# A four-batch transformer block on eight cores: the output projection in the weighed values' bank, drained by ScalarE, and a second half of each pair with fewer changes of tiling

## The chip, the cores and the metric

The kernel runs on the 8 cores of one Trainium2 chip. Every core runs the same program. The metric is the time on the device in microseconds (us) of the slowest core. A core has TensorE (PE in the profile; its weight loads are shown apart as PEld), VectorE (DVE), ScalarE (ACT), GpSimd (POOL) and SyncE (SP), which here issues the transfers.

## The reference

Two transformer layers over 4 batches of 1024 tokens of 128 channels. Only the first attention matters here:

```
h = layernorm(x)                                   # per token
q, k, v = h @ wq.T, h @ wk.T, h @ wv.T             # 16 heads of 64
q, k = rotary(q), rotary(k)
p = softmax(causal(q @ k.T * 64**-0.5))            # per batch and head, 1024 x 1024
out = (p @ v) over heads, side by side, @ wo.T     # back to 128 channels
x = x + layernorm(out)
```

After it come a gated feed-forward layer over all tokens, a second attention, and a mixture of experts. The change leaves those parts alone.

## The kernel before, in words

**Pairs.** The first attention is done by 32 pairs of heads, `g` = 0 to 31, 8 for each of the 4 batches; pair `g` belongs to batch `g // 8`. A pair works through 8 tiles of 128 keys (`kt`). For each it computes scores (keys by queries, both heads side by side on the two 64-row halves of the array), takes exponentials on ScalarE into one of three buffers `p0`, and weighs the values with them into the bank pair `av`. Below the text calls `scores(g, kt, c)` S, `weigh(g, kt, c)` W, with `c` the half of the queries. From `kt` = 4 on only `c` = 1 is left, because of the causal mask. This is the second half of a pair.

**The row maxima.** The softmax needs each query's largest score first. It is found ahead of time by nine visits (`max_visit`, 0 to 8) that compute scores of queries by keys, which VectorE reduces. Visits 0 to 4 of pair `g + 2` are made in the second half of pair `g`, visits 5 to 8 of pair `g + 1` in the first half. Visits 0, 1 and 3 use the scores' first bank pair (`st`, c = 0), the others the two banks of `ms`. `maxima` turns the result (a transpose), `minus_maxima` on ScalarE negates it, and SyncE carries it to the row that the next pair's first scores add in.

**What else uses `ms`.** Its two banks, `bank[0]` and `bank[1]`, are handed out by `take`: to the query and key projections `project`, the values' projection `values`, the sums of the exponentials `sum_keys`, the transposed tokens `transposed_x`, `maxima`, and the output projection `project_out`. Whoever takes a bank waits until its last reader is done.

**Three tilings.** On TensorE, S and visits are 64 rows by 128 columns (64*128 in the profile), W is 128 by 64, `sum_keys` 128 by 32, `maxima` 128 by 16, and the projections are 128 by 128.

**The output projection.** A batch's first half of tokens is projected at the end of pair 8b + 9, the second at the end of pair 8b + 10 (for b = 0 to 2: pairs 9, 10, 17, 18, 25, 26). At the start of the pair behind it (`half_out`: 10, 11, 18, 19, 26, 27) VectorE takes the layer norm's moments straight from PSUM and writes the centred values to `y` (`attention_out`); `add_attention` scales and adds them at the pair's end. The last batch is done in the same way behind the 32 pairs.

**The next batch's tokens.** In pairs 4, 12 and 20 (`next_tokens`) VectorE takes the moments of 8 token tiles at the start, and normalises them at the end (`batch_tokens`). One pair later they are turned by `transposed_x`.

**VectorE's order.** It is written by hand: `turn` does the rotary embedding of the coming pairs in three steps (multiply from PSUM, shuffle, add), `visits` reduces, `query_low_parts` splits the queries, `scale_out` divides by the sums. POOL adds up the exponentials (`add_keys`), forms differences of keys, and takes the inverse roots (L1183) for which the layer norms wait. ScalarE's order in a pair is in its own `pair`.

## Time and profile before

| | us |
|---|---|
| median of 3 runs | 1602.64 |
| lowest, highest | 1601.55, 1605.56 |
| the profiled execution's own time | 1606.91 |
| its span (slowest core, number 2) | 1605.1 |
| spans of the 8 cores | 1591.7 to 1605.1 |

The span is from the first to the last instruction of a core; the execution's own time holds the launch too. The profile is of the slowest core. A row of the timeline gives start, length, engine, line, operation, what it writes and reads, and how many instructions were merged. Ends of matmuls are modelled, so starts are safer to subtract than ends. The value in brackets is the engine's idle time before the row, and who ended it.

### The profile page before, as it was taken

The page shows a single profiled execution, that of the slowest core. Times are in us where ns is not written, and L with a number is a line of the kernel's source. Part 1 is how long each engine was busy: PE and PEld are TensorE (multiplying, and loading weights), DVE is VectorE, ACT ScalarE, POOL GpSimd, SP SyncE. Part 2 cuts the span into 40 slices and gives each one's busy share as a digit, 9 for nine tenths or more (in the row PEclk, how much of TensorE's full clock was granted, in tenths as well). Part 3 has the DMA queues.
Part 4 walks back from the last instruction along what each step waited for, and adds up shares of the span by engine and source line. Part 5 has one row for each costly group of instructions (what it writes and reads, how often), then busy time and mean ns, then how long its engine had stood idle before and what let it go on. Part 6 is the DMA issues. An engine that isn't in the chain of part 4 may idle for free. (4 is left out here: it accounts for less than half of the span.)

```text
span 1605.1 us, 27838 instructions; the slowest of 8 cores (1591.7 to 1605.1 us)
## 1 busy us (share of the span) xinstructions
PE 1391.6 (87%) x10568; PEld 795.4 (50%) x10568; DVE 1140.8 (71%) x1954; ACT 669.1 (42%) x918; POOL 933.4 (58%) x717
## 2 busy tenths in 40 slices
PE   3699989999989999998899999999687678998296
PEld 2355545556544555554455555455365344555165
DVE  4788878877787888778888877883367867563523
ACT  1145534553344455334345533455211335665032
POOL 2178867886666788666678866788424434330000
PEclk8699999999998999999899999999799778999688
DMA  3001000110000010000001000001030000000000
GB/s 109 4 7 38 20 20 20 29 30 20 20 20 20 20 38 20 20 20 20 20 20 39 20 20 20 20 22 44 27 126 22 1 1 1 1 1 2 0 1 8
DMA packets 19973, 36.38 MB, mean 23 GB/s; under 512 B 3904, under 2 KB 13824, under 8 KB 19456
## 3 DMA queue, kind: packets, MB, share of 16 engines
q1 hardware_dynamic: 19840, 34.59, 7.5%
q8 instruction: 85, 1.39, 0.4%
q14 instruction: 48, 0.39, 0.1%
HBM read 33.50 MB, written 0.52 MB: 21 GB/s over the span
## 5 line engine op out<-in xcount | busy, mean ns | idle before, releaser
L1213 POOL TENSOR_TENSOR area<-area 128x640 f32<-128x640 f32 (+5 forms) x256 | 335.6, 1337 | 7.9 <-ACT area L996 7.9
L996 ACT ACTIVATE area<-st 128x1024 f32<-128x1024 f32 (+3 forms) x256 | 200.3, 809 | 232.0 <-PE st L536 157.6
L536 PE MATMUL st<-ops 64*128 64x512 f32 (+3 forms) x2304 | 280.5, 362 | 5.3 <-ACT p_more L996 2.6
L1439 DVE TENSOR_REDUCE mxs<-ms 128x2 f32<-128x1024 f32 (+3 forms) x283 | 237.1, 866 | 42.4 <-PE ms L503 36.6
L536 PEld LDWEIGHTS st<-ops 64*128 64x128 f32 x2304 | 193.6, 188 | 144.9 <-issue 105.9
L1335 DVE TENSOR_TENSOR extra<-ms,area 128x1024 f32<-128x1024 f32 x128 | 153.6, 1220 | 88.2 <-PE ms L474 88.2
L560 PE MATMUL av<-area 128*64 128x512 f32 (+3 forms) x1024 | 203.1, 503 | 2.5 <-ACT area L996 2.5
L1183 POOL TENSOR_TENSOR rstd<-var,neghalf 128x8 f32<-128x8 f32 (+3 forms) x34 | 49.7, 1462 | 256.8 <-DVE var L1352 256.7
L1213 POOL TENSOR_TENSOR area<-area,p_more 128x768 f32<-128x768 f32 (+3 forms) x128 | 171.8, 1363 | 5.7 <-ACT p_more L996 5.6
L1439 DVE TENSOR_REDUCE mxs<-st 128x2 f32<-128x1024 f32 (+2 forms) x101 | 120.9, 1201 | 58.8 <-PE st L503 53.9
L474 PE MATMUL ms<-xT,w 128*128 128x512 f32 x256 | 147.6, 685 | 3.7 <-ACT xT L943 1.7
L943 ACT ACTIVATE ops<-area 128x1024 fp32r<-128x1024 f32 x96 | 101.4, 1056 | 114.6 <-DVE area L1335 91.8
L996 ACT ACTIVATE p_more<-st 128x1024 f32<-128x1024 f32 (+2 forms) x128 | 100.0, 808 | 114.0 <-PE st L536 76.4
L495 PE MATMUL ms<-ops 64*128 64x512 f32 (+1 forms) x566 | 112.1, 409 | 30.2 <-DVE y L1465 7.6
L1335 DVE TENSOR_TENSOR area<-extra 128x512 f32<-128x512 f32 x128 | 129.8, 1017 | 4.2
L943 ACT ACTIVATE area<-ms 128x512 f32<-128x512 f32 (+1 forms) x100 | 59.4, 595 | 161.8 <-PE ms L574 112.0
L1634 DVE TENSOR_REDUCE mxs<-ms 128x1 f32<-128x512 f32 x128 | 85.4, 688 | 34.7 <-PE ms L777 34.5
L1206 POOL COPY area<-area 128x128 f32<-128x128 f32 x42 | 12.7, 303 | 166.0 <-ACT area L943 154.2
L560 PE MATMUL av<-p_more,area 128*64 128x512 f32 (+3 forms) x512 | 101.3, 503 | 0.0
L1403 DVE STREAM_SHUFFLE extra<-extra 128x512 f32<-128x512 f32 x128 | 93.8, 736 | 0.0
L1287 POOL TENSOR_TENSOR parts<-parts,area 128x512 fp32r<-128x512 f32 x32 | 41.1, 1289 | 86.4 <-ACT area L1072 86.0
L474 PEld LDWEIGHTS ms<-xT,w 128*128 128x128 f32 x256 | 44.4, 204 | 84.4 <-issue 54.5
(180 smaller groups left out, 2418.7 us busy)
## 6 DMA issues: line engine op xcount, KB each, us to landing
area<-inverse SPq DMA_DIRECT2D x64, 256.0 KB, 3.9
area<-wmoe SPq DMA_DIRECT2D x8, 514.0 KB, 11.3
w<-wl SPq DMA_DIRECT2D x32, 128.0 KB, 2.1
w<-wl SPq DMA_DIRECT2D x32, 64.0 KB, 1.9
rows<-area SPq DMA_DIRECT2D x128, 2.0 KB
area<-late SPq DMA_DIRECT2D x1, 1622.5 KB, 8.6
x_all<-x_in SPq DMA_DIRECT2D x1, 1536.0 KB, 13.9
area<-rope SPq DMA_DIRECT2D x1, 1024.0 KB, 10.0
```

The costliest lines, as they stand in the source:

```text
L474: nc.tensor.matmul(take(j % 2), w0[:, kind, :], xT[:, batch_of(g) % 2, c * CH:(c + 1) * CH], start=True, stop=True).then_inc(full_dve, 1)
L495: last[h] = nc.tensor.matmul(to[:, h, off:off + width], QH[u][r, i * P:(i + 1) * P], KH[g % 2][r, c * CH:c * CH + width], start=True, stop ...
L536: last[h] = nc.tensor.matmul(st_pair[c][:, h, a - c * CH:CH], k[r], q[r, a:z], start=(kt == 0 and n == 0), stop=(n == len(products) - 1), ...
L560: mm = nc.tensor.matmul(av[h * C0:(h + 1) * C0, a:z], v0[:, g % 2, kt, h * C0:(h + 1) * C0], p0[(TILES * g + kt) % SPARE][:, h, a:z], star ...
L943: return nc.scalar.activation(dst, src, ACT.Copy)
L996: nc.scalar.activation(p0[(TILES * g + kt) % SPARE][:, :, a:z], st_pair[c][:, :, a - c * CH:CH], ACT.Exp, scale=SCALE0).then_inc(exps, 1)
L1183: nc.gpsimd.tensor_tensor(rstd[:, 0:n], var[:, 0:n], neghalf[:].broadcast_to([P, n]), ALU.pow).then_inc(rstd_ready, 1)
L1213: done = nc.gpsimd.tensor_tensor(total[:, cols], total[:, cols], this[:, cols], ALU.add)
L1335: return nc.vector.tensor_tensor(dst, a, b, op)
L1403: nc.vector.stream_shuffle(turned[:, j % 2, 1], turned[:, j % 2, 1], SWAP).then_inc(dve_own, own.up())
L1439: last = nc.vector.tensor_reduce(columns[:, c if i >= 4 else 2, :, i], source[:, :, off:off + width], AX.X, ALU.max)
L1634: nc.vector.tensor_reduce(mx[:, c, column:column + 1], source, AX.X, ALU.max).then_inc(m_free, 1)
```

## The change

- In the second half of a pair the order on TensorE is written out: `maxima` comes right behind `values`, W of tiles 4 and 5 stand together, and so do W of tiles 6 and 7, behind the next pair's first scores.
- `maxima` writes to `half1[0]`, the first bank of `av`, and no longer to a bank of `ms`.
- `project_out` of the first three batches writes to `half1[0]` too. ScalarE copies it to `y` (`drain_out`), behind the next pair's first two exponentials. The next pair's first W waits for that copy.
- VectorE takes the moments from `y` in SBUF (`drained_moments`), behind `query_low_parts` instead of at the pair's start, and `add_drained` normalises in place and adds. The next batch's moments move to the same place. The last steps of both, `add_drained` and `batch_tokens`, now stand ahead of `turn(g + 3)`.
- POOL's inverse roots for both move from `kt` 2 to `kt` 6.

```diff
--- before.py
+++ after.py
@@ -71,11 +71,9 @@
           [(6, 1, 3 * P), (4, 1, P)], [(5, 1, 2 * P), (1, 0, 2 * P)], [(2, 0, 3 * P), (0, 0, P)]]
 EARLY_VISITS = 5
-VISITS_BEFORE = {4: (0,), 5: (1,), 6: (3,)}
-VISITS_BEHIND = {0: (5,), 1: (6,), 2: (7,), 3: (8,), 5: (2,), 6: (4,)}
 ON_SCORES = (0, 1, 3)
-VALUES_AT, TURN_MAXIMA, TURN_X = 4, 4, 2
+VALUES_AT, TURN_X = 4, 2
 TURN_ORDER = [(0, 0), (0, 1), (1, 0), (1, 1), (2, 0), (2, 1), (0, 2), (0, 3), (1, 2), (1, 3), (2, 2), (2, 3)]
 KEYS_IN_STEP = {0: 2, 1: 3}
@@ -506,9 +505,11 @@
                     last[h].then_inc(max_full[h], 1)
             def maxima(g):
-                to = take(0, by=(rows_ready, g + 1))
+
+                if g > 0:
+                    pe.wait_ge(av_free, 2 * g - 1)
                 pe.wait_ge(mx_ready, g + 1)
-                nc.tensor.transpose(to[0:2 * TILES, 0:P], mxs[:, g % 2, 2, :], at["ident"]).then_inc(full_act, 1)
+                nc.tensor.transpose(half1[0][0:2 * TILES, 0:P], mxs[:, g % 2, 2, :], at["ident"]).then_inc(full_act, 1)
             def scores(g, kt, c):
@@ -555,6 +556,8 @@
                         pe.wait_ge(values_ready, 2 * (g + 1))
                     if g > 0:
                         pe.wait_ge(av_free, 2 * (g - 1) + c + 1)
+                    if c == 0 and g > PAIRS and g % PAIRS in (2, 3):
+                        pe.wait_ge(out_drained, 2 * (batch_of(g) - 1) + g % PAIRS - 1)
                 last = kt == z // P - 1
                 for h in range(2):
                     mm = nc.tensor.matmul(av[h * C0:(h + 1) * C0, a:z], v0[:, g % 2, kt, h * C0:(h + 1) * C0],
@@ -579,7 +582,13 @@
                 if half == 0:
                     pe.wait_ge(scaled, PAIRS * (b + 1))
-                to = take(0)
+                if b < B - 1:
+
+                    pe.wait_ge(av_free, 2 * (PAIRS * (b + 1) + half + 1) + 1)
+                    pe.wait_ge(rows_ready, PAIRS * (b + 1) + half + 3)
+                    to = half1[0]
+                else:
+                    to = take(0)
                 for p in range(PAIRS):
                     slot = (PAIRS * b + p) % SLOTS
                     for i in range(4):
@@ -587,7 +596,7 @@
                         mm = nc.tensor.matmul(to[:, i * P:(i + 1) * P], outT[:, slot, k * P:(k + 1) * P],
                                               at["wo0"][:, p * D:(p + 1) * D], start=(p == 0 and i == 0),
                                               stop=(p == PAIRS - 1), skip_group_check=True)
-                mm.then_inc(full_dve, 1)
+                mm.then_inc(full_act if b < B - 1 else full_dve, 1)
             def visits(g, numbers):
                 if g < ALL:
@@ -595,19 +604,11 @@
                         max_visit(g, n)
             def pair(g):
-                for kt in range(TILES):
-                    if kt == TILES - 1 and g + 1 < ALL:
-                        for c in (1, 0):
-                            scores(g + 1, 0, c)
-                    visits(g + 2, VISITS_BEFORE.get(kt, ()))
-                    if kt + 1 < TILES:
-                        for c in ((1, 0) if kt + 1 < 4 else (1,)):
-                            scores(g, kt + 1, c)
-                    for n in VISITS_BEHIND.get(kt, ()):
-                        visits(g + (1 if n >= EARLY_VISITS else 2), (n,))
-                    if kt == VALUES_AT and g + 1 < ALL:
-                        values(g + 1)
-                    for c in range(kt // 4, CHUNKS):
+                for kt in range(4):
+                    for c in ((1, 0) if kt + 1 < 4 else (1,)):
+                        scores(g, kt + 1, c)
+                    visits(g + 1, (EARLY_VISITS + kt,))
+                    for c in range(CHUNKS):
                         weigh(g, kt, c)
                     if kt == 0 and g > 0:
                         sum_keys(g - 1)
@@ -615,8 +616,25 @@
                         project(g + 2, KEYS_IN_STEP[kt])
                     if kt == TURN_X and g % PAIRS == PAIRS - 3 and batch_of(g) + 1 < B:
                         transposed_x(batch_of(g) + 1)
-                    if kt == TURN_MAXIMA and g + 1 < ALL:
-                        maxima(g + 1)
+
+                visits(g + 2, (0,))
+                scores(g, 5, 1)
+                if g + 1 < ALL:
+                    values(g + 1)
+                    maxima(g + 1)
+                visits(g + 2, (1,))
+                scores(g, 6, 1)
+                visits(g + 2, (2,))
+                for kt in (4, 5):
+                    weigh(g, kt, 1)
+                visits(g + 2, (3,))
+                scores(g, 7, 1)
+                visits(g + 2, (4,))
+                if g + 1 < ALL:
+                    for c in (1, 0):
+                        scores(g + 1, 0, c)
+                for kt in (6, 7):
+                    weigh(g, kt, 1)
                 if g + 3 < ALL:
                     for j in range(CHUNKS):
                         project(g + 3, j)
@@ -964,7 +982,7 @@
                 act.wait_ge(full_act, full.next())
                 if g > 0:
                     act.wait_ge(rows0_loaded, 2 * DMAS * g)
-                nc.scalar.mul(mrows[0:2 * TILES, :], bank[0][0:2 * TILES, 0:P], -1.0).then_inc(rows_ready, 1)
+                nc.scalar.mul(mrows[0:2 * TILES, :], half1[0][0:2 * TILES, 0:P], -1.0).then_inc(rows_ready, 1)
             def drain_sums(g):
                 act.wait_ge(full_act, full.next())
@@ -976,6 +994,12 @@
                 for half in range(2):
                     act.wait_ge(full_act, full.next())
                     copy(xT[:, b % 2, half * CH:(half + 1) * CH], bank[half]).then_inc(xT_ready, 1)
+
+            def drain_out(b, half):
+                act.wait_ge(full_act, full.next())
+                if b > 0:
+                    act.wait_ge(attended, 2 * (b - 1) + half + 1)
+                copy(y[:, 4 * half:4 * half + 4, :].rearrange("p n d -> p (n d)"), half1[0]).then_inc(out_drained, 1)
             def drain_av(g, c):
                 act.wait_ge(av_full, 2 * g + c + 1)
@@ -1001,6 +1025,8 @@
                     exponentials(g, kt, c)
                     if (kt, c) == (0, 0) and g > 0:
                         drain_av(g - 1, 1)
+                    if (kt, c) == (0, 0) and g > PAIRS and g % PAIRS in (2, 3):
+                        drain_out(batch_of(g) - 1, g % PAIRS - 2)
                     if (kt, c) == (1, 0) and g > 0:
                         drain_sums(g - 1)
                     if (kt, c) == (1, 0) and g + 2 < ALL:
@@ -1234,7 +1260,7 @@
                 key_low_parts(g)
             for g in range(ALL):
                 for kt in range(1, TILES):
-                    if kt == 2 and (g > PAIRS and g % PAIRS in (2, 3) or g % PAIRS == PAIRS - 4 and batch_of(g) + 1 < B):
+                    if kt == 6 and (g > PAIRS and g % PAIRS in (2, 3) or g % PAIRS == PAIRS - 4 and batch_of(g) + 1 < B):
                         inverse_roots()
                     if kt == 6 and g + 2 < ALL:
@@ -1475,6 +1501,22 @@
                 last.then_inc(attended, 1)
                 dve.wait_ge(attended, 2 * b + half + 1)
+            def drained_moments(b, half):
+
+                dve.wait_ge(out_drained, 2 * b + half + 1)
+                moments(4, lambda i: y[:, 4 * half + i, :])
+
+            def add_drained(b, half):
+                dve.wait_ge(rstd_ready, rstd_done.next())
+                for i in range(4):
+                    tile = y[:, 4 * half + i, :]
+                    last = nc.vector.tensor_scalar(tile, tile, mv[:, i, 0:1], rstd[:, i:i + 1], ALU.subtract, ALU.mult)
+                settle(last)
+                first = b * TILES + 4 * half
+                x = x_all[:, first:first + 4, :]
+                tt(x, x, y[:, 4 * half:4 * half + 4, :], ALU.add).then_inc(attended, 1)
+                dve.wait_ge(attended, 2 * b + half + 1)
+
             def batch_tokens(b, known=False):
                 normalise(TILES, lambda i: x_all[:, b * TILES + i, :], lambda i: y[:, i, :], normal, known)
@@ -1496,10 +1538,6 @@
                 half_out = g > PAIRS and g % PAIRS in (2, 3)
                 next_tokens = g % PAIRS == PAIRS - 4 and batch_of(g) + 1 < B
                 turn(g + 2, (1, 0), (2, 0))
-                if half_out:
-                    attention_out(g % PAIRS - 2)
-                if next_tokens:
-                    moments(TILES, lambda i: x_all[:, (batch_of(g) + 1) * TILES + i, :])
                 visits(g + 1, 5)
                 turn(g + 2, (1, 1), (2, 1), (0, 2), (1, 2))
                 visits(g + 1, 6)
@@ -1512,14 +1550,18 @@
                 visits(g + 2, 0)
                 if g + 2 < ALL:
                     query_low_parts(g + 2)
+                if half_out:
+                    drained_moments(batch_of(g) - 1, g % PAIRS - 2)
+                if next_tokens:
+                    moments(TILES, lambda i: x_all[:, (batch_of(g) + 1) * TILES + i, :])
                 visits(g + 2, 1, 2, 3, 4)
                 if g > 0:
                     scale_out(g - 1)
-                turn(g + 3, (0, 0), (0, 1))
                 if half_out:
-                    add_attention(batch_of(g) - 1, g % PAIRS - 2)
+                    add_drained(batch_of(g) - 1, g % PAIRS - 2)
                 if next_tokens:
                     batch_tokens(batch_of(g) + 1, known=True)
+                turn(g + 3, (0, 0), (0, 1))
             read, gates = Tally(ms_dve), Tally(sg_ready)
```

TensorE in the second half of pair 9, before. L536 with the masks L541 and L544 are S, L495 visits with the masks L500 and L503, L482 `values`, L511 `maxima`, L560 W, L474 `project`:

```order
771 L482 MATMUL ms<-w,xT 128x128 x8
772 L560 MATMUL av<-area 64x512 x2
773 L511 MATMUL ms<-cst,mxs 16x128
774 L495 MATMUL st<-ops 128x512 x2
...
780 L495 MATMUL ms<-ops 128x512 x2
781 L560 MATMUL av<-p_more,area 64x384 x2
782 L495 MATMUL st<-ops 128x512 x2
...
786 L495 MATMUL ms<-ops 128x512 x2
787 L560 MATMUL av<-area 64x256 x2
788 L536 MATMUL st<-ops 128x512 x6
...
793 L544 MATMUL st<-mask_ops 128x128 x2
794 L560 MATMUL av<-area 64x128 x2
```

The same place after the change, where the lines are L481 `values`, L512 `maxima`, L494 visits, L537 to L545 S, and L563 W:

```order
771 L481 MATMUL ms<-w,xT 128x128 x8
772 L512 MATMUL av<-cst,mxs 16x128
773 L494 MATMUL st<-ops 128x512 x2
...
779 L494 MATMUL ms<-ops 128x512 x2
780 L563 MATMUL av<-area 64x512 x2
781 L563 MATMUL av<-p_more,area 64x384 x2
782 L494 MATMUL st<-ops 128x512 x2
...
786 L494 MATMUL ms<-ops 128x512 x2
787 L537 MATMUL st<-ops 128x512 x6
...
792 L545 MATMUL st<-mask_ops 128x128 x2
793 L563 MATMUL av<-area 64x256 x2
794 L563 MATMUL av<-area 64x128 x2
```

The four groups of W have become two, and visit 4 (row 786) is now followed at once by the next pair's first scores (row 787).

VectorE around the start of pair 10, before: the projections' first multiplications (L1335, row 274), then the layer norm's moments and centring from PSUM (rows 277 to 280), then visit 5:

```order
274 L1335 TENSOR_TENSOR extra<-ms,area 128x1024 x2
275 L1403 STREAM_SHUFFLE extra<-extra 128x512
276 L1335 TENSOR_TENSOR area<-extra 128x512
277 L1346 BN_STATS stats<-ms 128x6 x4
278 L1350 BN_AGGR mv<-stats 128x2 x4
279 L1352 TENSOR_SCALAR var<-mv 128x4
280 L1465 TENSOR_SCALAR y<-ms,mv 128x128 x4
281 L1439 TENSOR_REDUCE mxs<-ms 128x2
```

The second half of pair 10 on VectorE after the change, from visit 0 (row 291) and the queries' low parts (row 292) to the multiplications of pair 13 (row 303):

```order
291 L1465 TENSOR_REDUCE mxs<-st 128x2
292 L1361 TENSOR_TENSOR ops<-area,ops 128x1024
293 L1372 BN_STATS stats<-y 128x6 x4
294 L1376 BN_AGGR mv<-stats 128x2 x4
295 L1378 TENSOR_SCALAR var<-mv 128x4
296 L1465 TENSOR_REDUCE mxs<-st 128x2
...
300 L1361 TENSOR_TENSOR area<-area 128x1024
301 L1513 TENSOR_SCALAR y<-y,mv,rstd 128x128 x4
302 L1361 TENSOR_TENSOR x_all<-x_all,y 128x512
303 L1361 TENSOR_TENSOR extra<-ms,area 128x1024 x2
```

The moments have moved from ahead of visit 5 to between visits 0 and 1, and read `y`; the normalising has moved ahead of the multiplications.

## Rows read from the trace of the kernel before

**Rows 1.** Cores: span and mean granted clock of TensorE.

```profile
core 1: 1603.6 us, clock 0.940
core 2: 1605.1 us, clock 0.936
```

**Rows 2.** Stretches: from:to, length, busy time by engine, granted clock, DMA.

```profile
582.34:612.93 30.59, 29.98 (x246) 16.16 (x247) 25.34 (x33) 15.39 (x21) 25.41 (x19) 1.00 0.09 26
205.23:240.99 35.76, 32.81 (x245) 17.14 (x246) 28.25 (x41) 15.39 (x21) 26.53 (x20) 0.92 0.08 22
365.00:405.70 40.70, 38.48 (x316) 23.47 (x312) 29.52 (x49) 15.39 (x21) 25.38 (x19) 1.00 0.07 19
110.60:1142.20 1031.60, 970.33 (x7854) 539.49 (x7854) 806.05 (x1128) 468.49 (x644) 785.41 (x593) 0.98 0.09 24
```

**Rows 3.** Waits of TensorE in the 32 pairs: total us, times, longest.

```profile
PE ms L574 <- DVE mxs L1439: 18.4, 7, 3.8
PE ms L495 <- DVE y L1465: 7.6, 6, 1.6
PE st L495 <- ACT ops L943: 4.4, 7, 1.7
PE ms L587 <- DVE extra L1335: 3.0, 6, 0.6
```

**Rows 4.** Timeline of TensorE: where one tiling gives way to another.

```profile
403.83 1.94 PE L560 MATMUL av<-p_more,area 128*64 128x512 f32 x8
405.70 1.06 PE L574 MATMUL ms<-area,ones 128*32 128x512 f32 x8
...
598.67 1.08 PE L560 MATMUL av<-area 128*64 128x512 f32 x4
599.68 0.28 PE L511 MATMUL ms<-cst,mxs 128*16 128x128 f32 x1
...
604.13 0.97 PE L536 MATMUL st<-ops 64*128 64x512 f32 x6
604.94 0.40 PE L536 MATMUL st<-ops,ones_row 64*128 64x512 f32 x2
605.17 0.86 PE L536 MATMUL st<-ops 64*128 64x512 f32 x6
605.88 0.40 PE L536 MATMUL st<-ops,ones_row 64*128 64x512 f32 x2
```

**Rows 5.** Timeline of TensorE and ScalarE: scores, masks and the exponential behind.

```profile
420.42 0.79 PE L536 MATMUL st<-ops 64*128 64x384 f32 x6 [0.42 <-ACT area L996]
...
602.37 0.45 PE L536 MATMUL st<-ops 64*128 64x128 f32 x6
602.70 0.23 PE L544 MATMUL st<-mask_ops 64*128 64x128 bf16 x2
603.03 0.38 ACT L996 ACTIVATE area<-st 128x256 f32<-128x256 f32 x1 [1.30 <-PE st L544]
603.12 0.49 PE L495 MATMUL ms<-ops 64*128 64x512 f32 x2 [0.20 <-DVE mxs L1439]
603.55 0.65 PE L560 MATMUL av<-area 128*64 128x256 f32 x4
```

**Rows 6.** Timeline of VectorE: moments, tokens, low parts, reduction of visit 1.

```profile
200.95 1.64 DVE L1346 BATCH_NORM_STATS2 stats<-x_all 128x6 f32<-128x128 f32 x8
203.86 1.23 DVE L1439 TENSOR_REDUCE mxs<-ms 128x2 f32<-128x1024 f32 x1
236.14 2.13 DVE L1360 TENSOR_SCALAR y<-x_all,mv,rstd 128x128 f32<-128x128 f32 x8
...
597.44 1.28 DVE L1335 TENSOR_TENSOR ops<-area,ops 128x1024 fp32r<-128x1024 f32 x1
600.62 1.23 DVE L1439 TENSOR_REDUCE mxs<-st 128x2 f32<-128x1024 f32 x1 [1.91 <-PE st L503]
607.84 2.35 DVE L1335 TENSOR_TENSOR extra<-ms,area 128x1024 f32<-128x1024 f32 x2 [1.31 <-PE ms L474]
```

More of the change, by code:

```diff
@@ L294, in block_program @@
         inv_ready, scaled, attended = sem("inv_ready"), sem("scaled"), sem("attended")
+        out_drained = sem("out_drained")
         ms_dve, ms_act, ms_free, sg_ready = sem("ms_dve"), sem("ms_act"), sem("ms_free"), sem("sg_ready")
```

## The prediction

> **What bounds the kernel now.** I read the spans of the cores first, then TensorE's busy time by stretches, its waits, and last the timelines of one pair on each engine. The 32 pairs of the first attention take 1031.6 of the 1605.1 us, and the change touches nothing else. A pair with nothing special in it takes 30.59 us, of which TensorE is busy 29.98, VectorE 25.3 and POOL 25.4, at a granted clock of 1.00 [rows 2]. So TensorE is the bound, and in such a pair only its own work or a wait of its own counts. Other pairs are longer. Pair 4's stretch takes 35.76 us at a clock of 0.92. TensorE's waits in the 32 pairs [rows 3] name the causes: the sums' products wait for VectorE's reductions, 18.4 us in 7 places; visit 5 waits until VectorE has centred the output projection, 7.6 us in 6 places; visit 0 waits for ScalarE's high parts of the keys, 4.4 us in 7; the output projection waits until its bank is free, 3.0 us in 6. All but a small rest of these stand in or right behind pairs in which VectorE has layer norm work at the start.
>
> The sum is made against the profiled execution, 1606.9 us. The median of the runs is 1602.6, 4.3 less, and I carry the difference over.
>
> **1. Fewer changes of tiling.** Eight W matmuls in one stretch take 405.70 - 403.83 = 1.87 us up to the next tiling, four alone take 599.68 - 598.67 = 1.01 [rows 4]. Two stretches of four would take 2.02, so an own stretch costs W 0.15 us. On the other side, the first six score matmuls behind a change take 604.94 - 604.13 = 0.81 us and the same six without one 605.88 - 605.17 = 0.71 [rows 4]. So 0.10 us of weight load is not hidden there. I split W's 0.15 into 0.10 of draining and 0.05 for weights of 64 columns, half of 128, and take 0.10 of draining for every change (an estimate from these rows). The order shows ten changes in a second half before and seven after. Gone are: values to W (0.15) and W to maxima (0.10), for one values to maxima (0.10); rows to W (0.15); W to rows (0.20). That is 0.50 us a pair.
>
> The page "TensorE: Matmul & The Clock Gate" of the Trainium skill (step by step, the drain) lets the last column take some 128 cycles to reach the edge, 0.053 us at 2.4 GHz, where the rows above give about 0.10. By the page's figure a pair would gain some 0.14 us less, 4 us in all. I go by the rows.
>
> **2. A wait goes, another comes.** Before, scores 7 start at 602.37 and their last mask at 602.70. Visit 4 behind them waits for VectorE and starts at 603.12, and W 6 follows at 603.55, 1.18 us after scores 7 [rows 5]. Without a wait it would be 0.33 to the mask, 0.10 weights, 0.23 for two matmuls of 512 (605.17 - 604.94 [rows 4]) and 0.10 draining: 0.77. So this wait costs 0.41. In the new order visit 2 is ahead of W 4 and W 5, some 2.4 us before visit 4, and VectorE needs 1.13 to 1.23 a visit, so the wait goes. But now the next pair's first scores stand right behind visit 4, and they overwrite the bank that scores 7 filled. ScalarE starts its exponential 603.03 - 602.70 = 0.33 behind the mask and takes 0.38 [rows 5]. For the release I take 0.05, an estimate: a tenth of the 0.33 would be too quick, and the 0.33 itself holds the matmul's own run. That is 0.76 behind the mask, where 0.33 would do: 0.43 of waiting, and 0.10 for weights that cannot be loaded ahead. Net: 0.50 + 0.41 - 0.53 = 0.38 us a pair, in 30 pairs (31 and 30 lack parts): **-11.4 us**. If the new wait were hidden it would be 0.91, if the draining were small and the wait 0.3 longer, nothing. Those are the ends.
>
> **3. The output projection in its own bank.** It no longer asks for a bank that VectorE still multiplies from: **-3.0** [rows 3]. Visit 5 behind it no longer waits for the centring: **-7.6**. New is that the first W waits for ScalarE's copy. Its bounds: no less than the 0.38 of an exponential over 256 elements a row [rows 5], no more than the 1.28 that VectorE takes for 1024 [rows 6]; it lies nearer the lower end, and I take 0.7 with 0.3 to its start. ScalarE is busy only half of a pair [rows 2]. Between the projection's end and that W stand two groups of scores (0.94 and 0.71 [rows 4]) and visit 5, about 2 us. I cost it at nothing. If that cover were gone it would be 1.0 in 6 pairs, 6 us.
>
> **4. VectorE's moments.** At the pair's start VectorE is what comes late: it delays visit 5's reduction, and later the keys' rotation, so visit 0's wait. Moments of 8 tiles take 203.86 - 200.95 = 2.9 us [rows 6], those of 4 tiles about half and, in the old form, a centring besides. Without them the first half of these pairs looks like an ordinary one, and visit 0's waits of 4.4 go. So does the wait of the scores behind, 0.42 [rows 5] in 7 places, 2.9. Together **-7.3**.
>
> What do they cost where they go? VectorE is idle 1.91 us before visit 1's reduction at 600.62 [rows 6]. The change brings visit 1 forward by about 1.0 (W 4 is no longer ahead of it), which leaves 0.9 of cover. The 4 tiles' 1.5 us make that reduction 0.6 late, and nobody asks for it until visit 3, some 2.5 us after visit 1. The 8 tiles' 2.9 us end at 598.7 + 2.9 = 601.6, the reduction at 602.8, where visit 3 wants its bank at 601.9: 0.9 us, 1.0 with weights, in 3 pairs.
>
> At the pair's end, normalising 8 tiles (2.13 us [rows 6]) now stands ahead of the multiplications. VectorE was idle there for 1.31 us before 607.84 [rows 6], but the delay of 1.0 just named does not shorten its own chain, which has been held up by the moments too: of the 1.31 some 0.4 is left, and the multiplications end 1.3 to 1.7 us later. They free the banks for visit 5: I take 1.3 in 3 pairs. For the 4 tiles it is 4 x 0.27 plus an addition of 512 columns, half of 1.28 [rows 6], 1.8 with the settling: 0.8 late in the 3 pairs (11, 19, 27) that have no output projection behind them to cover it. New waits: 3 x 2.3 + 3 x 0.8 = 9.3. The waits of the sums' products were 18.4 (7 places, the longest 3.8: behind the moments at the start of pairs 4, 12 and 20, behind the tokens one pair later, and behind add_attention before pair 28) and go whole, since VectorE's chain from scale_out to visit 5 is no longer than TensorE's. 18.4 - 9.3 = **-9.1**.
>
> **5. The clock.** At 0.98 over 1031.6 us, core 2 loses about 20 us to TensorE's lower clock [rows 2]: the stretch of pair 4 has 0.92, the ordinary one 1.00. The fall comes with stretches in which TensorE had just waited up to 3.8 us at a time [rows 3]. The stretch of pair 9 holds such a wait of 1.2, the kind that reaches 1.6 at most, and stayed at 1.00 [rows 2]. The new waits are 1.0 and 1.3, so I take the clock to stay at 2.4 GHz. Core 1, only 1.5 us shorter, has a clock 0.004 higher over 1604 us, that is 6 us less to regain [rows 1]. It sets the end then: **-14**.
>
> **Sum.** 11.4 + 3.0 + 7.6 + 7.3 + 9.1 + 14 = 52.4 us. From 1606.9 that is 1554.5 for a profiled execution, and 1550 for the median.
>
> **Rivals.** A measurement of this kernel tells about 0.3%, 5 us, from no change.
>
> A: the waits go as above, but the clock still falls at pairs 4, 12, 20, where two new waits of 1.0 and 1.3 stand 12 us apart. For it speaks that a fall needs no single long wait in any row; against it the wait behind the projection that brought none. 14 us stay: 1564. Chance 0.15.
>
> B: the exponential of scores 7 does not hold up the next pair's scores, since the modelled ends misplace it. 0.53 x 30 = 16 us more gain: 1534. Chance 0.11.
>
> C: ordinary pairs gain nothing, the draining being shorter and the new wait longer than taken. 11.4 us stay: 1561. Chance 0.11.
>
> D, slower: ScalarE stands between scores 7 and the next pair's exponentials with the high differences of the keys, which POOL has to form first, and POOL now has the inverse roots ahead of them. Each microsecond that POOL is late beyond its slack then holds up the next pair's scores. For it speaks that POOL is busy 25.4 of 30.6 us [rows 2]; against it that this leaves 5.2 free, and that the roots stand in 9 pairs of 32. It decides from the point at which every one of 30 pairs loses 52 / 30 = 1.7 us to it, so with POOL's work in each longer by 5.2 + 1.7 = 6.9. At twice that loss the time would be 1655. Chance 0.03.
>
> E: the gains of 3 to 5 come back as waits in the second halves, because VectorE has as much to do as before and only its place changes, and ordinary pairs do not gain: no change, 1600. Against it: VectorE is idle 5 of 30.6 us in an ordinary pair [rows 2]. Chance 0.02.
>
> My forecast has the rest, 0.58, with a range of its own of 1541 to 1559. The whole range is 1533 to 1569, from B to A with some of C. Faster has all but D and E, 0.95; same 0.02; slower 0.03.
>
> **What the changed kernel's profile would show.** Ordinary pairs 30.2 us from sums to sums at a clock of 1.00 (steps 1 and 2). The next pair's first scores wait about 0.4 us for the exponential of scores 7, visit 4 for nobody. No wait for the centring behind the output projection, and no wait of the projection for its bank; no wait of the first W for ScalarE's copy (3). Visit 0 waits for ScalarE nowhere; visit 3 waits about 0.9 in pairs 4, 12, 20, and visit 5 about 1.3 in 5, 13, 21 and 0.9 in 12, 20, 28 (4). The waits of the sums' products go from 18.4 to near nothing. The clock over the 32 pairs is 0.99 to 1.00 on all cores (5). I would be wrong above all if the clock still falls (A), or if the wait for the exponential of scores 7 is not 0.4.

## The result: 1578 us, half of the gain forecast

The changed kernel takes 1577.97 us (1576.56 to 1579.45), a ratio of 0.9842 [0.9823, 0.9862] to the one before. It is faster by 1.6%, some 25 us (24.7 between the medians), where 52 were forecast, and it lies outside the range of 1533 to 1569. All times here are medians of fast executions; some executions of any of these kernels are slower, with a lower clock on the cores of one or both halves of the chip (one of the kernel before took 1707). The profiled execution took 1577.4, with a span of 1575.5.

Stretches of the changed kernel, in the columns of [rows 2]: an ordinary pair, pair 9, pair 4, pairs 10, 11 and 12, each from sums to sums, and last the 32 pairs. (The first window is 0.05 too long: the sums of ordinary pairs start 30.15 us apart.)

```profile
600.20:630.40 30.20, 29.40 (x248) 16.34 (x249) 25.34 (x33) 15.05 (x21) 25.46 (x19) 1.00 0.10 26
360.52:397.26 36.74, 36.25 (x309) 23.46 (x309) 25.67 (x33) 15.64 (x22) 25.44 (x19) 1.00 0.08 21
201.01:238.07 37.06, 31.52 (x245) 16.83 (x245) 34.11 (x59) 15.05 (x21) 27.07 (x20) 0.93 0.09 21
397.26:434.25 36.99, 36.33 (x311) 23.60 (x310) 32.32 (x47) 15.64 (x22) 26.99 (x20) 1.00 0.08 21
434.25:470.73 36.48, 31.76 (x248) 16.94 (x246) 33.14 (x48) 15.05 (x21) 27.01 (x20) 0.92 0.08 22
470.73:508.14 37.41, 31.90 (x248) 16.94 (x246) 32.90 (x57) 15.05 (x21) 27.05 (x20) 0.91 0.07 21
110.50:1115.00 1004.50, 948.90 (x7854) 542.53 (x7854) 809.64 (x1110) 462.96 (x650) 791.88 (x593) 0.98 0.09 24
```

The 32 pairs went from 1031.6 us [rows 2] to 1004.5, 27.1 of the 29.6 us between the two spans. The stretch of an ordinary pair is shorter by 0.4. Pair 10 took 40.9 before (from the sums at 405.70 [rows 4] to the next at 446.59) and takes 37.0. But pair 4 is longer, 37.06 for 35.76 [rows 2], and its clock, 0.93, has hardly risen. The mean clock of the 32 pairs is still 0.98.

TensorE's waits in the 32 pairs, in the columns of [rows 3]:

```profile
PE ms L494 <- DVE extra L1361: 26.8, 22, 4.3
PE st L537 <- ACT area L1020: 6.3, 15, 1.0
PE st L494 <- DVE mxs L1465: 4.5, 9, 1.1
```

All four waits of [rows 3] are gone. The sums' products wait for no reduction any more (18.4), nothing waits for a centring (7.6), and so on. In their place one is new that matters: visit 5 waits for VectorE's multiplications, 26.8 us in all. Of these, 24.3 stand in six places: pairs 5, 12, 13, 20, 21 and 28 wait 3.92, 3.98, 3.89, 4.27, 3.90 and 4.29. The forecast had six waits in these places too, of 1.3 and 0.8, together 6.3.

Here is VectorE before pair 13's visit 5, in its timeline (start, length, then the instruction; what stands in brackets is idle time and its releaser):

```profile
494.99 1.36 DVE L1361 TENSOR_TENSOR area<-area 128x1024 f32<-128x1024 f32 x1
496.27 4.93 DVE L1386 TENSOR_SCALAR y<-x_all,mv,rstd 128x128 f32<-128x128 f32 x8
501.13 2.34 DVE L1361 TENSOR_TENSOR extra<-ms,area 128x1024 f32<-128x1024 f32 x2
```

POOL over the same time:

```profile
494.53 3.23 POOL L1239 TENSOR_TENSOR area<-area 128x256 f32<-128x256 f32 x4
497.73 2.37 POOL L1222 TENSOR_TENSOR ops<-area,ops 128x1024 fp32r<-128x1024 f32 x1
```

And TensorE's visit 5 with the W matmuls behind it:

```profile
503.62 0.80 PE L494 MATMUL ms<-ops 64*128 64x512 f32 x2 [3.89 <-DVE extra L1361]
```

Normalising 8 tiles takes 4.93 us. I had priced it at 2.13 [rows 6]. The eight do not slow down alike, as the durations of single instructions show (least, median and greatest, in ns). First these eight in the changed kernel, then the eight of [rows 6] in the kernel before:

```profile
L1386 DVE TENSOR_SCALAR y<-x_all,mv,rstd x8: 333/416/2409, 496.3 to 500.9; 128x128 f32<-128x128 f32 x8
```

```profile
L1360 DVE TENSOR_SCALAR y<-x_all,mv,rstd x8: 336/339/342, 236.1 to 237.9; 128x128 f32<-128x128 f32 x8
```

One of the eight takes 2.41 us instead of 0.34. It starts at 497.77, 0.04 behind POOL's low parts of the keys (497.73, 2.37 us), and ends at 500.18, 0.08 behind them. The four after it, with POOL idle, take 0.34 each. In the row of before, POOL's low parts had run from 232.78 to 235.14 and were over when the normalising began at 236.14:

```profile
232.78 2.36 POOL L1196 TENSOR_TENSOR ops<-area,ops 128x1024 fp32r<-128x1024 f32 x1
```

The duration that I took from that row was one with POOL idle.

The addition of `add_drained` has the same trouble. Its 512 columns take 2.74 to 2.77 us in all six places, always beside POOL's low parts:

```profile
460.90 2.77 DVE L1361 TENSOR_TENSOR x_all<-x_all,y 128x512 f32<-128x512 f32 x1
```

```profile
460.74 2.39 POOL L1222 TENSOR_TENSOR ops<-area,ops 128x1024 fp32r<-128x1024 f32 x1
```

The Trainium skill, in "SBUF — State Buffer", section "SBUF: two separate sides", states a rule for this: VectorE and GpSimd share a pair of SBUF ports, which an instruction of VectorE that uses both ports, or that reads two operands from SBUF while GpSimd reads SBUF too, holds against GpSimd, or finds held, for a whole instruction; the other waits. The trace agrees: 2.41 us against the 2.37 of POOL's instruction, and the multiplications that have one operand in PSUM (`extra<-ms,area`) take 1.21 to 1.23 us each with POOL busy or not. I had not weighed this rule, and it speaks against step 4.

### The profile page after: what moved, and what is told of

The parts are those of the page before. It is cut to its first block, busy times and chain, and to the rows that moved or that the text cites. A ratio compares the mean times of both kernels' runs of the same rounds, so it can differ in the third digit from the quotient of the medians.

```text
span 1575.5 us, 27832 instructions; the slowest of 8 cores (1569.4 to 1575.5 us)
## 1 busy us (share of the span) xinstructions
PE 1361.4 (86%) x10568; PEld 794.9 (50%) x10568; DVE 1144.2 (73%) x1936; ACT 663.1 (42%) x924; POOL 939.8 (60%) x717
## 4 chain that ended last, share of the span: by engine, by line
PE 68%; DVE 18%; issue 7%; ACT 3%; POOL 3%; DMA 1%; SPq 0%; DVEq 0%; POOLq 0%; ACTq 0%
PE av L563 16%; PE st L537 13%; PE ms L473 6%; PE ms L494 5%; PE ms L481 4%; DVE mxs L1465 3%; PE av L596 3%; DVE extra L1361 3%; DVE area L1386 2%; PE st L494 2%; DVE area L1361 2%; PE ms L577 2%; PE ms L795 2%; PE st L904 2%; PE av L914 2%
## 5 line engine op out<-in xcount | busy, mean ns | idle before, releaser
L1239 POOL TENSOR_TENSOR area<-area 128x640 f32<-128x640 f32 (+5 forms) x256 | 342.6, 1366 | 1.7 <-ACT area L1020 1.7
L537 PE MATMUL st<-ops 64*128 64x512 f32 (+3 forms) x2304 | 276.1, 357 | 10.5 <-ACT area L1020 6.9
L537 PEld LDWEIGHTS st<-ops 64*128 64x128 f32 x2304 | 195.1, 185 | 133.7 <-issue 100.4
L563 PE MATMUL av<-area 128*64 128x512 f32 (+3 forms) x1024 | 204.0, 513 | 2.2 <-ACT area L1020 2.2
L1239 POOL TENSOR_TENSOR area<-area,p_more 128x768 f32<-128x768 f32 (+3 forms) x128 | 176.0, 1395 | 0.7 <-ACT p_more L1020 0.7
L494 PE MATMUL ms<-ops 64*128 64x512 f32 (+1 forms) x566 | 113.1, 413 | 40.8 <-DVE extra L1361 27.6
L473 PE MATMUL ms<-xT,w 128*128 128x512 f32 x256 | 140.8, 656 | 3.6 <-ACT xT L961 1.7
L1361 DVE TENSOR_TENSOR area<-extra 128x512 f32<-128x512 f32 x128 | 112.6, 882 | 4.2
L563 PE MATMUL av<-p_more,area 128*64 128x512 f32 (+3 forms) x512 | 103.7, 513 | 0.0
L563 PEld LDWEIGHTS av<-area 128*64 128x64 f32 x1024 | 61.7, 138 | 56.5 <-issue 37.7
```

Source lines behind the costliest of these rows:

```text
L473: nc.tensor.matmul(take(j % 2), w0[:, kind, :], xT[:, batch_of(g) % 2, c * CH:(c + 1) * CH], start=True, stop=True).then_inc(full_dve, 1)
L494: last[h] = nc.tensor.matmul(to[:, h, off:off + width], QH[u][r, i * P:(i + 1) * P], KH[g % 2][r, c * CH:c * CH + width], start=True, stop ...
L537: last[h] = nc.tensor.matmul(st_pair[c][:, h, a - c * CH:CH], k[r], q[r, a:z], start=(kt == 0 and n == 0), stop=(n == len(products) - 1), ...
L563: mm = nc.tensor.matmul(av[h * C0:(h + 1) * C0, a:z], v0[:, g % 2, kt, h * C0:(h + 1) * C0], p0[(TILES * g + kt) % SPARE][:, h, a:z], star ...
L1239: done = nc.gpsimd.tensor_tensor(total[:, cols], total[:, cols], this[:, cols], ALU.add)
L1361: return nc.vector.tensor_tensor(dst, a, b, op)
```

## Theories, and what was run

**P (held):** VectorE's normalising and adding, with all operands in SBUF, are held until POOL's instruction in progress ends. So normalising and adding cost 2.5 to 3 us more where the change puts them, visit 5 waits, and these waits, not the moving as such, bring the lower clock of step 5.

**O (order):** only the place counts. Whatever stands ahead of the multiplications makes visit 5 late, with or without POOL.

Each kernel was timed in turn with the kernel before on its chip (1604.45 us for e1 to e4, 1602.43 for e5 to e7):

| kernel | us | ratio [95%] | pair 12, sums to sums |
|---|---|---|---|
| changed kernel | 1577.97 | 0.9842 [0.9823, 0.9862] | 37.4, clock 0.91 |
| e1_turn_first | 1569.43 | 0.9786 [0.9769, 0.9802] | 35.3, 0.95 |
| e2_pool_holds | 1560.7 | 0.9734 [0.9719, 0.9748] | 34.5, 0.95 |
| e3_scores7_first | 1577.92 | 0.9848 [0.9822, 0.9873] | 37.4, 0.91 |
| e4_tiling_only | 1590.12 | 0.9917 [0.9897, 0.9936] | 35.3, 0.93 |
| e5_drain_only | 1592.14 | 0.9934 [0.9919, 0.9949] | 37.6, 0.91 |
| e6_act_norm | 1549.92 | 0.9670 [0.9654, 0.9686] | 31.5, 1.00 |
| e7_act_norm_split | 1555.34 | 0.9704 [0.9689, 0.9718] | 35.5, 0.92 |

### e1_turn_first: the multiplications ahead again

```diff
+                turn(g + 3, (0, 0), (0, 1))
                 if half_out:
                     add_drained(batch_of(g) - 1, g % PAIRS - 2)
                 if next_tokens:
                     batch_tokens(batch_of(g) + 1, known=True)
-                turn(g + 3, (0, 0), (0, 1))
```

> The changed kernel, with the multiplications of the coming pair ahead of add_drained and batch_tokens again, as before the change. Both theories let visit 5's waits of 3.9 to 4.3 us fall to the ordinary 0.13. Theory P (VectorE's normalising is long because POOL's instruction under way holds it up): here batch_tokens falls into POOL's idle time and takes 2.1 us again instead of 4.9, but in the half_out pairs the addition still meets POOL's low parts, so the sums' products wait about 2.2 us behind pairs 4, 12, 20 and 2.5 to 3 behind 11, 19, 27: 15 us of waiting for 24, and about 1565 us. Theory O (only the order counts, its length is its own): batch_tokens takes 4.9 us here too, the sums wait about as long as visit 5 did, and the time stays at 1575 to 1580.

Measured: 1569.43 us. Visit 5 waits only 0.13 to 0.16 in the six places, and the sums' products wait again:

```profile
PE ms L577 <- DVE mxs L1465: 16.0, 6, 3.0
PE ms L494 <- DVE extra L1361: 6.7, 26, 0.9
```

The wait has only moved. It is 2.4 behind the tokens and 2.7 to 3.0 behind `add_drained`. So the order decides who waits, and moving the work back only trades a wait of 3.9 at visit 5 for one of 2.4 behind it. The eight tiles of pair 4 took 2.39 us here, for 4.93 in the changed kernel: POOL's low parts (225.50 to 227.89) now ran beside the multiplications from PSUM, which took 1.22 each as ever, and held only the first tile, for 0.59. The addition of `add_drained` took 0.69 in all six places, where I had expected it to meet POOL's low parts again; the sums waited 2.7 to 3.0 there all the same. So the place costs something without POOL too. In pair 12 the clock was 0.95. The time came out 4 us above what I expected, and well under O's 1575 to 1580.

### e2_pool_holds: POOL keeps its low parts back

In nine pairs POOL waits with the keys' low parts until VectorE has normalised or added.

```diff
+                if g > PAIRS and g % PAIRS in (2, 3):
+                    pool.wait_ge(attended, 2 * (batch_of(g) - 1) + g % PAIRS - 1)
+                if g % PAIRS == PAIRS - 4 and batch_of(g) + 1 < B:
+                    pool.wait_ge(xn_ready, batch_of(g) + 2)
```

> The changed kernel, in which POOL, in the nine pairs with half_out or next_tokens, waits with the keys' low parts (its instruction of 2.37 us) until VectorE has finished add_drained or batch_tokens. Theory P: batch_tokens falls from 4.9 to about 2.7 us (it still meets the last sums of exponentials), the addition from 2.8 to under 1, visit 5's waits from 3.9 to 4.3 to between 1.5 and 2.2, and the time from 1578 to 1555 to 1566, by what the clock gives back. Theory O: batch_tokens stays at 4.9 us, visit 5 waits 3.9, and the time is 1578 or some more.

This kernel leaves VectorE's order as it is, so O expects nothing of it, or a loss from POOL's waiting. It gains 17 us on the changed kernel. VectorE in pair 12 of this kernel:

```profile
487.12 2.85 DVE L1390 TENSOR_SCALAR y<-x_all,mv,rstd 128x128 f32<-128x128 f32 x8
489.90 2.34 DVE L1365 TENSOR_TENSOR extra<-ms,area 128x1024 f32<-128x1024 f32 x2
```

POOL and TensorE of this kernel, there:

```profile
490.06 2.36 POOL L1222 TENSOR_TENSOR ops<-area,ops 128x1024 fp32r<-128x1024 f32 x1 [1.44 <-DVE y L1390]
...
492.39 0.49 PE L494 MATMUL ms<-ops 64*128 64x512 f32 x2 [1.81 <-DVE extra L1365]
```

The eight tiles take 2.85 us instead of 4.93 (what is above 2.13 comes from POOL's small additions, which run on; the five tiles behind them take 0.33 each), and visit 5 waits 1.8 to 2.2. The addition takes 0.69, for 2.74 to 2.77. P is right and O falls as the account of the 4 us. But the six waits still sum to 11.8 where I had forecast 6.3, so POOL's low parts are the larger part of the miss and not all of it: the small additions of POOL stay, and beside them the four projected tiles take 2.27 us for the 1.08 that I took. The clock tells something besides, in these stretches of pairs 4, 11 and 12:

```profile
199.29:233.81 34.52, 31.06 (x246) 16.79 (x246) 32.08 (x59) 15.04 (x21) 27.10 (x20) 0.95 0.09 23
429.45:461.92 32.47, 29.69 (x247) 16.59 (x246) 29.90 (x47) 15.04 (x21) 27.04 (x20) 1.00 0.09 25
461.92:496.46 34.54, 31.11 (x245) 16.79 (x245) 32.03 (x59) 15.05 (x21) 27.09 (x20) 0.95 0.09 23
```

Pair 11's stretch ends in a wait of 1.92, at pair 12's visit 5, and keeps its clock. Those of pairs 4 and 12 end in shorter ones, 1.84 and 1.81, and lose some, and these have waits of 1.15 and 0.34 before, at visits 3 and 4. That resembles rival A's case. But the two waits of 2.2 (pairs 20 and 28), which have none above 0.34 before them, brought the clock down to 0.50 as well; of the six, pair 12's 1.92 alone did not. What decides it, these runs do not settle.

### e3_scores7_first: the wait for the exponential of scores 7

Scores 7 ahead of visit 3, so that their exponential is further ahead of the bank's next use.

```diff
-                visits(g + 2, (3,))
                 scores(g, 7, 1)
+                visits(g + 2, (3,))
                 visits(g + 2, (4,))
```

> The changed kernel with scores 7 ahead of visit 3 instead of behind it. My account says that the next pair's first scores wait 0.36 us, and reload their weights for 0.1, for the exponential of scores 7: with visit 3 between them that wait falls under 0.1 and an ordinary pair from 30.15 to about 29.75, 12 us in all, 1566. The rival: the scores of c = 0 then wait for visit 3's reduction, which is 0.3 us later, and the pair stays at 30.1, 1578.

Measured: 1577.92 us, no change, and my expectation is refuted. The wait of the next pair's first scores did go, from 0.36 to about 0.1. But an ordinary pair takes 30.15 us as before. TensorE and VectorE at the end of such a pair of e3, whose sums start at 600.76 and 630.91:

```profile
621.27 1.23 DVE L1465 TENSOR_REDUCE mxs<-st 128x2 f32<-128x1024 f32 x1 [0.98 <-PE st L494]
621.49 0.97 PE L537 MATMUL st<-ops 64*128 64x512 f32 x6
...
622.64 0.96 PE L537 MATMUL st<-ops 64*128 64x512 f32 x6
```

The first group of scores starts 20.73 us behind the pair's sums, 0.23 earlier than in the changed kernel (621.20 - 600.24). The second is only 0.09 earlier (622.64 - 600.76 against 622.21 - 600.24), and by the next sums nothing is left. The second group's bank is that of visit 3, which this kernel issues later: VectorE's reduction of it ends at 622.50. One release takes the place of the other; that accounts for 0.14 of the 0.23, and the last 0.09 I did not trace. So removing this wait alone is worth nothing here.

### e4_tiling_only and e5_drain_only: the change in two parts

e4 takes the kernel before and gives TensorE the new second half (and the maxima's bank that goes with it), nothing else:

```diff
-                for kt in range(TILES):
...
+                visits(g + 2, (2,))
+                for kt in (4, 5):
+                    weigh(g, kt, 1)
+                visits(g + 2, (3,))
+                scores(g, 7, 1)
+                visits(g + 2, (4,))
```

> The kernel before with the new order of the second half of a pair and the maxima in the first bank of av, but with the output projection in ms, its centring from PSUM and all of VectorE's and POOL's order as before. If the ordinary pair's 0.43 us is all from the order: 30.15 in an ordinary pair, special pairs as before, 1588 to 1592. If it took the projection's move too: 30.4 or more and 1598 or more.

Measured: 1590.12 us, 14.3 less than before. An ordinary pair in its row, and TensorE's waits in the special ones as they were in [rows 3]:

```profile
574.99:605.14 30.15, 29.38 (x245) 16.29 (x246) 25.31 (x33) 15.04 (x21) 25.47 (x19) 1.00 0.10 26
```

```profile
PE ms L575 <- DVE mxs L1449: 18.5, 7, 3.9
...
PE ms L495 <- DVE y L1475: 7.6, 6, 1.6
```

e5 is the changed kernel with TensorE's old second half:

```diff
+                for kt in range(TILES):
+                    if kt == TILES - 1 and g + 1 < ALL:
+                        for c in (1, 0):
+                            scores(g + 1, 0, c)
+                    visits(g + 2, VISITS_BEFORE.get(kt, ()))
...
-                visits(g + 2, (2,))
-                for kt in (4, 5):
-                    weigh(g, kt, 1)
```

> The changed kernel with the old order of a pair's second half on TensorE, so only the output projection's bank, ScalarE's copy and the new places of VectorE's and POOL's work. If the parts add up: ordinary pairs at 30.58 us, the projection's pairs without waits, visit 5 waiting about 4 us in six places (or a little less, since visit 1 comes 1 us later and the moments have more cover), the clock as low as in the changed kernel: 1590 to 1594. If VectorE's moments were cover-limited by the new order (rival), visit 3 or 4 no longer waits in pairs 4, 12, 20 and the time is 1586 or less.

Measured: 1592.14 us, 10.3 less than before. An ordinary pair takes 30.59 us (575.38 to 605.97). Visit 5's wait is there as in the changed kernel, 2.0 us in pair 5 and 3.6 to 4.0 in the other five places, and the stretch of pair 11 has the low clock:

```profile
PE ms L496 <- DVE extra L1354: 23.8, 22, 4.0
```

```profile
438.36:474.84 36.48, 32.05 (x248) 16.59 (x246) 33.16 (x48) 15.16 (x21) 27.00 (x20) 0.92 0.08 22
```

The two parts give 14.3 and 10.3, together 24.6, as much as the whole change (24.7). They are nearly independent. Tiling gave what steps 1 and 2 said. Steps 3 to 5 were forecast at 3.0 + 7.6 + 7.3 + 9.1 + 14 = 41.0 and gave 10.3.

### e6_act_norm: normalising on ScalarE

If P is right, the cure is an engine that does not meet POOL there. ScalarE is busy 15 us of a pair. It normalises as scale x + shift, where POOL forms the shift from the negated mean; VectorE keeps the moments and the addition. In pairs 4, 12 and 20 the multiplications then come right behind scale_out; in the six others only the addition still stands ahead of them.

```diff
+            def normalised(source, first, n, offset=0):
+                for i in range(n):
+                    k = offset + i
+                    last = nc.scalar.activation(y[:, first + i, :], source(i), ACT.Identity, scale=rstd[:, k:k + 1],
+                                                bias=shift[:, k:k + 1])
...
-                    batch_tokens(batch_of(g) + 1, known=True)
+                    rstd_done.next()
+                    normal.up()
```

> The changed kernel with the normalising of both kinds (4 projected tiles in six pairs, 8 token tiles in three) on ScalarE, as one Identity with scale and bias for a tile; POOL makes the bias behind the roots, VectorE keeps the moments and the addition. Theory P and theory O both take 4.9 and about 2.5 us off VectorE ahead of the multiplications. Visit 5's waits go from 3.9 to 4.3 to under 0.5 us everywhere, if the addition meets only short instructions of POOL; the clock then stays at 1.00 but for the waits of 1.1 and 0.3 in pairs 4, 12, 20; 24 us of waits and 18 to 20 of clock: 1535 to 1540. If VectorE's chain were late for another reason, the waits would stay over 2 us and the time over 1560.

Measured: 1549.92 us, 28 less than the changed kernel and the best of all. Stretches of pairs 4, 11 and 12, and the 32 pairs:

```profile
201.34:232.81 31.47, 29.52 (x245) 16.44 (x246) 28.55 (x51) 17.98 (x29) 27.30 (x21) 1.00 0.10 25
...
428.58:460.90 32.32, 29.88 (x248) 16.49 (x247) 29.75 (x44) 16.45 (x25) 27.07 (x21) 1.00 0.09 25
460.90:492.36 31.46, 29.52 (x245) 16.45 (x246) 28.51 (x51) 17.98 (x29) 27.28 (x21) 1.00 0.10 25
...
110.80:1085.00 974.20, 935.60 (x7854) 541.72 (x7854) 793.47 (x1071) 481.09 (x699) 790.01 (x602) 1.00 0.10 25
```

ScalarE's normalising, beside the multiplications of pair 5 on VectorE:

```profile
227.70 2.36 DVE L1387 TENSOR_TENSOR extra<-ms,area 128x1024 f32<-128x1024 f32 x2 [0.72 <-PE ms L476]
...
228.47 1.65 ACT L1012 ACTIVATE y<-x_all,shift,rstd 128x128 f32<-128x128 f32 x4
```

POOL's low parts (228.35, 2.40 us) run through both, and neither is longer for it: a tile takes ScalarE 0.48 us, 480 to 502 ns in all 48. Visit 5 waits no more than 0.7 anywhere. The clock is 1.00 in the row of the 32 pairs, and pairs 4 and 12, which took 37 us, take 31.5. The waits of visits 3 and 4 in pairs 4, 12 and 20 (1.2 and 0.34) are still there and brought no fall. My expectation of the time missed by 10 us. Behind the last pair's sums e6 takes 469 us (1079.84 to 1549.3), where the changed kernel takes 462 (1113.1 to 1575.5). In that part a matmul waits 6.3 us for VectorE, where it waited 2.2 in the changed kernel. The trace shows what makes VectorE late there: a multiplication in SBUF of the last pair, which took 1.63 us in the changed kernel, takes 7.84 here, beside a row of POOL's additions.

```profile
1073.02 7.84 DVE L1387 TENSOR_TENSOR area<-area 128x1024 f32<-128x1024 f32 x1 [6.58 <-DMA area<-inverse]
1073.17 4.44 POOL L1262 TENSOR_TENSOR area<-area 128x512 f32<-128x512 f32 x4
...
1078.89 0.90 POOL L1262 TENSOR_TENSOR area<-area 128x128 f32<-128x128 f32 x2
```

POOL's eight additions follow each other without a gap up to 1079.79, and VectorE's instruction ends 1.07 behind the last. So it was held through all eight, and not only until the one in progress ended: P as I worded it is too mild where POOL has a queue of work. In e7 a multiplication at the same place took 5.59 us in this way, and on core 2 of e6 it took 7.72; on other cores of e6 it took 1.25 to 2.4.

### e7_act_norm_split: the next batch's moments in two fours

```diff
-                    moments(TILES, lambda i: x_all[:, (batch_of(g) + 1) * TILES + i, :], negated=True)
+                    moments(4, lambda i: x_all[:, (batch_of(g) + 1) * TILES + i, :], negated=True)
...
+                if next_tokens:
+                    moments(4, lambda i: x_all[:, (batch_of(g) + 1) * TILES + i, :], negated=True, at=4)
```

> As the kernel with the normalising on ScalarE, but the moments of the next batch's 8 token tiles in two halves, four where they stand and four behind visit 4. Visit 3's wait of 1.15 us and visit 4's of 0.34 in pairs 4, 12 and 20 shrink to the 0.18 and 0.34 of the half_out pairs; the second four lie in VectorE's idle time ahead of the multiplications, and visit 5 waits 0.1 to 0.5 longer. 2 to 4 us less than the kernel without the split, about 1534.

Measured: 1555.34 us, 5 more than e6, where less was expected. The wait of visit 3 went to 0.24 as meant in pairs 4 and 12 (in pair 20 it stayed at 1.18). But in these two pairs the second four moments push VectorE's scale_out, a multiplication with both operands in SBUF, under POOL's low parts. VectorE and POOL of this kernel in pair 4, then visit 5 of pair 5:

```profile
224.21 3.48 DVE L1394 TENSOR_TENSOR area<-area 128x1024 f32<-128x1024 f32 x1
224.23 2.38 POOL L1253 TENSOR_TENSOR ops<-area,ops 128x1024 fp32r<-128x1024 f32 x1
...
230.11 0.80 PE L497 MATMUL ms<-ops 64*128 64x512 f32 x2 [3.27 <-DVE extra L1394]
```

3.48 us for what takes 1.36 in the changed kernel (above), and a wait of 3.3 behind it. In pair 20 POOL's low parts met a small operation of the moments instead (0.38 us became 2.34), and visit 5 waited 1.08. An unplanned second case of P, with another operation.

## Why the forecast was wrong

**Steps 1 and 2, tiling and the two waits: right** in their sum; the prices of the single changes of tiling were not measured apart. An ordinary pair went from 30.59 to 30.15, 0.44 less, for 0.38. The wait for the exponential of scores 7 is there, as the rows show that end such a pair of the changed kernel:

```profile
620.67 0.38 ACT L1020 ACTIVATE area<-st 128x256 f32<-128x256 f32 x1 [2.15 <-PE st L545]
621.20 0.96 PE L537 MATMUL st<-ops 64*128 64x512 f32 x6 [0.36 <-ACT area L1020]
```

0.36 for the 0.43 that I took, and that is most of the 0.06. There is some luck in it: the scores start 0.15 behind the exponential's end (621.05), where I took 0.05, and visit 4 ahead of them covers 0.48 (620.36 to 620.84), where I took 0.33. Alone (e4) these steps gave 14.3 us for 11.4. Rival B falls, since the wait is there, and C, since ordinary pairs gain.

By the drain in "TensorE: Matmul & The Clock Gate" of the Trainium skill, 128 cycles, the estimate for the pair would have been 0.24 (0.38 - 0.14). The trace has 0.44, so the rows' 0.10 was the nearer price.

**Step 3, the projection's bank: right.** No wait for the centring, none for the bank, and none of W for the copy stands in pairs 9 and 10 or behind them, and pair 10 took 3.9 us less. ScalarE's copy takes 0.60 us, for 0.7.

**Step 4: failed, above all in one term.** The waits that it lets go did go: 18.4 at the sums, visit 0's 4.4 and the waits of the scores behind it. The wait of visit 3 came as said, 1.15 for 1.0, though with smaller ones beside it that I had not costed: 0.34 at visit 4 in all nine pairs, and 0.18 at visit 3 in the six with the projected tiles. Together the waits of visits 3 and 4 are 7.6 us (4.5 + 3.1), for 3.0. The term that failed is "visit 5: I take 1.3 in 3 pairs ... 0.8 late in the 3 pairs". It measured 3.9 to 4.3 in each, 24.3 us for 6.3. The failure is in the durations that it rests on, 2.13 for eight tiles and 4 x 0.27 with half of 1.28 for the additions. They came from a row where POOL had just finished, while the new place has POOL's low parts beside it. Measured in the new place: 4.93 for the eight, and for the additions 2.26 for four tiles (458.61 to 460.87) with 2.77 behind. e2 and e6 show that this is the cause: take POOL's low parts away from there, and the wait falls to 1.8 to 2.2; take VectorE's normalising away, and it falls to at most 0.7.

The trace of before did hold the warning. The same VectorE operation, 512 columns from SBUF to SBUF, had these durations in its 32 pairs:

```profile
L1335 DVE TENSOR_TENSOR area<-extra x115: 680/693/3422, 111.1 to 1077.5; 128x512 f32<-128x512 f32 x115
L1335 DVE TENSOR_TENSOR extra<-ms,area x114: 1207/1224/1227, 112.7 to 1074.0; 128x1024 f32<-128x1024 f32 x114
```

From 0.68 to 3.42 us with both operands in SBUF, and never more than 1.23 with one in PSUM. I had used only means of such groups.

**Step 5, the clock: failed, as a consequence.** It rested on "the new waits are 1.0 and 1.3". With waits of 3.9 to 4.3 the clock fell as it did before the change. TensorE around the wait of pair 5 in the changed kernel:

```profile
228.00:230.00 2.00, 1.63 (x17) 1.15 (x16) 2.00 (x1) 0.89 (x1) 2.00 (x1) 1.00 0.00 0
230.00:233.40 3.40, 0.00 (x0) 0.00 (x0) 3.40 (x9) 0.84 (x2) 0.04 (x1) 0.87 0.00 0
233.40:236.00 2.60, 2.45 (x10) 1.05 (x12) 2.50 (x6) 0.00 (x0) 0.00 (x0) 0.50 0.00 0
```

TensorE is idle for 3.4 us, then works at 0.50, which is 1.2 GHz. Behind pair 13's visit 5 W's eight matmuls took 3.68 us behind such a wait, for 1.87 [rows 4] at the full clock. A mean of 0.98 over 1004.5 us is again some 20 us lost. e6 shows what the clock and the waits are worth together, with TensorE's work the same: 1004.5 to 974.2, 30 us. Of these, 13 are in TensorE's busy time (948.90 to 935.60), which is the clock's part: the size of step 5, 14 us, was right, and its condition was not met.

So of the 52.4 forecast, 18 stayed in visit 5's waits (24.3 - 6.3), 14 in the clock and 4.6 in the waits of visits 3 and 4 (7.6 - 3.0), 37 together, and 28 are missing (1578 for 1550). Of the 9 of the other sign, 1.8 are what ordinary pairs gave more (0.06 x 30); the rest is not settled. Rival A had the clock falling, but for two waits of 1.0 and 1.3, and at 1564; e6, with these waits of 1.2 and 0.34 but none of 4, keeps its clock. None of the cases that I gave has the one that came.

e6 takes 1550, which is the number forecast. That does not make the forecast right, and the agreement is luck: in e6 VectorE does no normalising at all, visit 5 waits less than I took (4.0 us over all pairs), and the part behind the pairs takes 7 us more.

## What to carry to other kernels

Before an operation's duration is carried to another place, look at its least and greatest durations and at what POOL does there. Here VectorE's additions, multiplications and normalising with all operands in SBUF cost the remainder of POOL's instruction on top, or of several that followed without a gap, while work with an operand in PSUM, or on ScalarE, did not. And a wait of TensorE that grows from 1 us to 4 is paid more than once, because the half clock behind it comes on top: price the wait first, and the clock by it.

## What was not expected of the hardware

- VectorE's normalising, additions and multiplications within SBUF wait for POOL's instruction in progress: 0.34 us became 2.41 beside one of 2.37, 0.69 became 2.77 beside one of 2.39, and 1.36 became 3.48 beside one of 2.38. Reductions and multiplications from PSUM (1.21 to 1.23 us) and ScalarE's operations (0.48) did not change beside the same POOL instructions, nor did the moments' first operation on SBUF (0.27 to 0.28 in the changed kernel).
- The hold can last through a series of POOL's instructions: 7.84 us beside eight additions in e6.
- It goes the other way as well. In an ordinary pair POOL's second addition of 256 columns starts 0.06 us after a VectorE multiplication in SBUF of 1.21 us, and takes 1.74 where the first took 0.73. VectorE's takes its 1.21. These are the two additions of this row, with VectorE's beside them:

```profile
621.93 2.44 POOL L1239 TENSOR_TENSOR area<-area,p_more 128x256 f32<-128x256 f32 x2
```

```profile
622.58 1.21 DVE L1361 TENSOR_TENSOR area<-area 128x1024 f32<-128x1024 f32 x1
```

- ScalarE does scale and shift by a value for each partition in 0.48 us for 128 columns, where VectorE took 0.34 with POOL idle: slower by itself, and the kernel is 28 us faster for it.
- In the 32 pairs, up to the last one, a wait of TensorE of 1.0 to 1.7 us brought a lower clock twice only on the cores profiled: behind 1.66 in the kernel before, 17 us after a wait of 3.81, and in pair 20 of e7, where it fell to 0.50 some 2 us behind a wait of 1.18 and one of 0.34. The waits of 1.8 to 2.2 brought it down in all places but one (1.92 in e2), and all of 2.4 to 4.4 did. Behind the 32 pairs it is not so: there two waits of 2.5 and 2.7 left the changed kernel's clock at 1.00. The length of a wait alone does not tell the clock.
